# Gathering the edge pass's target features from a table instead of filling them by backward scans, and a 25th chunk of two tiles

## What was changed

The backward scans, the transposes and copies into YT in the GCN phase go. The prelude computes one more column of indices per tile, `whole`: the table row in which the last slot of each slot's segment is stored. The edge pass gathers by it straight into YT (98 further indirect DMAs), turns each chunk by four TensorE transposes (`td`) and writes it back to YT by one ScalarE copy (`dT`), ahead of the source rows' transposes (`tv`), which wait for `dT`. In the edge pass and in the hops the transposes, matrix products, scans and ScalarE copies of the 25th chunk cover its two tiles with edges only, and in the hops its row operations too. The layer phase has one buffer less of one kind (`LR` 4 to 3). The due times of the stream's ticks in the GCN phase no longer count the 60 us allowed for the scans.

```diff
 def gcn_graph(stream, lengths):
...
-            g.add("t", q, "pe", 0.5, due, [("xn", q)])
-            g.add("hh", q, "act", 0.6, due, [("t", q)])
-    for j in range(NCH):
-        due = begin[3] + j * fix / NCH
-        g.add("mk", j, "dve", 0.69, due, [("hh", 3 * NCH - 1 - j), ("fx", j - 2)])
-        g.add("fx", j, "dve", 1.27, due, [("mk", j), ("fx", j - 1)])
-    stream_graph(g, stream, even_due(begin[3] + fix, stream.ticks, STREAM_LEAD))
+    stream_graph(g, stream, even_due(begin[3], stream.ticks, STREAM_LEAD))
...
-                steps.mark("fx", dve.tensor_tensor_scan(
-                    YT[:, span_of(c)][:, ::-1], follows[:, c * CH + 1:(c + 1) * CH + 1][:, ::-1], kept[j % 2][:, ::-1],
-                    before, ALU.mult, ALU.add))
...
 def edge_graph(stream, length):
     g = Graph()
     for q in range(NCH):
-        due = q * length / NCH
+        due, part = q * length / NCH, filled(q) / CH
+        for t in tiles_in(q):
+            g.add(f"gd{t}", q, "pool", 1.3, due - 14, [("td", q - EV)], 2.5)
         for t in tiles_in(q):
             g.add(f"gv{t}", q, "pool", 1.3, due - 10, [("tv", q - EV)], 2.5)
...
-        g.add("tv", q, "pe", 0.5, due, [(f"gv{tiles_in(q)[-1]}", q), ("xa", q - 4)])
+        g.add("td", q, "pe", 0.5 * part, due, [(f"gd{tiles_in(q)[-1]}", q), ("xa", q - 4)])
+        g.add("dT", q, "act", 0.6 * part, due, [("td", q)])
+        g.add("tv", q, "pe", 0.5 * part, due, [(f"gv{tiles_in(q)[-1]}", q), ("dT", q)])
...
+            def gather_whole(q, t):
+                if t == 0:
+                    wait(pool, "td", q - EV)
+                k = q * TPC + t
+                pool.indirect_dma_start(YT[:, span_of(q, t, D)], None, table,
+                                        bass.IndirectOffsetOnAxis(g["whole"][:, k:k + 1], 0),
+                                        bounds_check=slots, oob_is_err=False).then_inc(d_in[q % EV], 16)
...
+                "td": turn("td", landed_whole, lambda q: YT[:, span_of(q)]),
...
+                "dT": step("dT", "td", lambda q: YT[:, span_of(q)], ACT.Identity),
...
 # hop_passes
             def turn(q, src):
-                for t in range(TPC):
+                for t in tiles_in(q % NCH):
...
-                steps.mark("run", dve.tensor_tensor_scan(agg[q % HA][:], follows[:, span_of(q % NCH)], bank(q)[:], before,
+                n = filled(q % NCH)
+                steps.mark("run", dve.tensor_tensor_scan(agg[q % HA][:, 0:n], follows[:, span_of(q % NCH, 0, n)],
+                                                         bank(q)[:, 0:n], before,
                                                          ALU.mult, ALU.add))
```

Seven small VectorE operations on the index rows, one more transpose and one more column copy in the prelude make `whole`:

```diff
+                whole = out_r[:, 6, :]
+                linked(dve.tensor_scalar(end_i[:], l_idx[:], -1.0, None, ALU.add))
+                linked(dve.tensor_scalar(part_i[:], end_i[:], P - 1, 2, ALU.bitwise_and, ALU.logical_shift_left))
+                linked(dve.tensor_copy(whole, part_i[:]))
+                linked(dve.tensor_scalar(part_i[:], end_i[:], 7, TPC - 1, ALU.logical_shift_right, ALU.bitwise_and))
+                linked(dve.tensor_tensor(whole, whole, part_i[:], ALU.add))
+                linked(dve.tensor_scalar(part_i[:], end_i[:], (1 << 14) - CH, None, ALU.bitwise_and))
+                linked(dve.tensor_tensor(whole, whole, part_i[:], ALU.add))
```

More of the change, by code:

```diff
@@ L209, in edge_table_tiles @@
         g[name] = sb("g_" + name, [P, NT], F32)
-    for name in ("dst", "last", "row", "tap"):
+    for name in ("dst", "last", "row", "tap", "whole"):
         g[name] = sb("g_" + name, [P, NT], I32)
@@ L788, in tiles_in, with filled @@
     return [t for t in range(TPC) if (c * TPC + t) * P < E]
+def filled(c):
+    return len(tiles_in(c)) * P
 def arrived(q, n):
@@ L929, in prelude_graph @@
     g.add("t2", 0, "pe", 0.3, due, [("cy", 0)])
-    g.add("dg", 0, "dve", 2.5, due, [("t2", 0)])
+    g.add("dg", 0, "dve", 4.3, due, [("t2", 0)])
     g.add("is", 0, "sp", 0.06, due, [("dg", 0)], 2.6)
@@ L977, in prelude @@
         first, last, f_idx, l_idx, far = (sb(n, [NT, P]) for n in ("first", "last", "f_idx", "l_idx", "far"))
-        out_r, out_c, inv_r = sb("out_r", [NT, 6, P]), sb("out_c", [P, 6, NT]), sb("inv_r", [NT, P])
+        out_r, out_c, inv_r = sb("out_r", [NT, 7, P]), sb("out_c", [P, 7, NT]), sb("inv_r", [NT, P])
+        end_i, part_i = sb("end_i", [NT, P], I32), sb("part_i", [NT, P], I32)
         row_f, row_l, carry_f, carry_l = (sb(n, [1, P + 1]) for n in ("row_f", "row_l", "carry_f", "carry_l"))
@@ L1125, in turn_rows @@
                 wait(pe, "dg", 0)
-                for k in range(6):
+                for k in range(7):
                     ins = pe.transpose(ps[k // 4][:, k % 4 * P:k % 4 * P + NT], out_r[:, k, :], w["ident"][0:NT, 0:NT])
@@ L1280, in slot_columns @@
                 linked(dve.tensor_copy(out_c[:, 0:4, :], ps[0][:].rearrange("p (k l) -> p k l", k=4)[:, :, 0:NT]))
[L1281 removed]
+                linked(dve.tensor_copy(out_c[:, 4:7, :], ps[1][:].rearrange("p (k l) -> p k l", k=4)[:, 0:3, 0:NT]))
                 dve.tensor_copy(g["row"][:], out_c[:, 1, :])
@@ L1285, in slot_columns @@
                 dve.tensor_copy(g["tap"][:], out_c[:, 5, :])
+                dve.tensor_copy(g["whole"][:], out_c[:, 6, :])
                 dve.tensor_copy(deg[:, 0, :], out_c[:, 2, :])
@@ L1410 @@
 SX, SN = 6, 3
-LV, LM, LA, LE, LX, LR = 6, 4, 4, 4, SX, 4
+LV, LM, LA, LE, LX, LR = 6, 4, 4, 4, SX, 3
 STREAM_LEAD = 6.0
@@ L1679, with gcn_graph @@
 GV, GO, GA, GB, GR, GX, GE = 6, 4, 3, 4, 4, 4, 4
-def gcn_graph(stream, lengths, fix):
+def gcn_graph(stream, lengths):
     g = Graph()
     begin = [sum(lengths[:k]) for k in range(5)]
-    last = lambda q: (("su", "ub", "hh")[q // NCH], q) if q >= 0 else None
+    last = lambda q: (("su", "ub", "x")[q // NCH], q) if q >= 0 else None
     for q in range(3 * NCH):
@@ L1711, in gcn_graph @@
         else:
-            g.add("tT", q, "act", 0.7, due, [("z", q), ("t", q - GE), ("store", q - GE)])
+            g.add("tT", q, "act", 0.7, due, [("z", q), ("store", q - GE)])
             g.add("tx", q, "pe", 0.5, due, [("tT", q)])
@@ L1737, in gcn_passes @@
         bU, bA, rows = sb("bU", GB, [P, P]), sb("bA", GB, [P, P]), sb("rows", GR, [P, P])
-        xr, ex, kept = sb("xr", GX, [P, CH]), sb("ex", GE, [P, CH]), sb("kept", 2, [P, CH])
+        xr, ex = sb("xr", GX, [P, CH]), sb("ex", GE, [P, CH])
         norm = Norm(nc, ctx, "gcn", 5)
@@ L1742, in gcn_passes @@
         stream = stream_of(nc, ctx, "gcn")
-        steps = stream.steps = Steps(nc, ctx, "gcn", gcn_graph(stream, lengths, fix).order())
+        steps = stream.steps = Steps(nc, ctx, "gcn", gcn_graph(stream, lengths).order())
         v_in, o_in, row_out = sems("v_in", GV), sems("o_in", GO), sems("row_out", GR)
@@ L1821, in turn_rows @@
                 if q >= 4:
-                    wait(pe, ("su", "ub", "hh")[(q - 4) // NCH], q - 4)
+                    wait(pe, ("su", "ub", "x")[(q - 4) // NCH], q - 4)
                 for t in range(TPC):
@@ L1849, in turn_x @@
                 steps.mark("tx", turn(q, ex[q % NCH % GE]))
[L1851 to L1855, removed]
+            steps.run({"tv": turn_rows, "tr": turn_sums, "tu": turn_u, "z": product, "tx": turn_x,
                        **stream_tensor(pe, stream)})
@@ L1933, in add_x @@
                                                          op0=ALU.mult, op1=ALU.add))
[L1935 to L1947, removed]
-                steps.mark("fx", dve.tensor_tensor_scan(
-                    YT[:, span_of(c)][:, ::-1], follows[:, c * CH + 1:(c + 1) * CH + 1][:, ::-1], kept[j % 2][:, ::-1],
-                    before, ALU.mult, ALU.add))
             dve.memset(agg[GA - 1][:, CH - 1:CH], 0.0).then_inc(zeroed, 1)
             dve.wait_ge(zeroed, 1)
-            steps.run({"run": run_on, "su": add_own, "u": scale, "ub": add_bias, "row": row, "x": add_x, "mk": last_only,
-                       "fx": fill, **norm.vector(dve, steps, lambda q: xr[(q - Q3) % GX], lambda q: wait(dve, "x", q)),
+            steps.run({"run": run_on, "su": add_own, "u": scale, "ub": add_bias, "row": row, "x": add_x,
+                       **norm.vector(dve, steps, lambda q: xr[(q - Q3) % GX], lambda q: wait(dve, "x", q)),
                        **stream_vector(dve, stream)})
@@ new lines, in edge_graph @@
+        g.add("vT", q, "act", 0.6 * part, due, [("tv", q), ("mb", q - EH)])
+        g.add("ma", q, "pe", 1.75 * part, due, [("vT", q)])
+        g.add("qa", q, "act", 0.7 * part, due, [("ma", q), ("up", q - EA)])
+        g.add("mb", q, "pe", 1.75 * part, due, [("qa", q)])
+        g.add("qb", q, "act", 0.7 * part, due, [("mb", q)])
+        g.add("mc", q, "pe", 1.75 * part, due, [("qb", q)])
+        g.add("qc", q, "act", 0.7 * part, due, [("mc", q), ("nb", q - EB)])
+        g.add("md", q, "pe", 1.75 * part, due, [("qc", q)])
@@ L1984, in edge_graph @@
+        g.add("qd", q, "act", 0.7 * part, due, [("md", q), ("tx", q - EB)])
```

(53 more changed lines are left out.)

21 lines of the change are left out of this document (3 added, 18 removed).

## The program it belongs to

```python
# layer 3: messages from both ends of each edge, averaged per target node
row, col = (edge_index[0], edge_index[1])
msg_in = concatenate([node_features[row], node_features[col]], axis=-1)
h = relu(msg_in @ Wm1 + bm1)
h = relu(h @ Wm2 + bm2)
messages = h @ Wm3 + bm3
agg = segment_sum(messages, col) / clip(count, 1.0)[:, None]
upd = relu(concatenate([node_features, agg], axis=-1) @ Wn1 + bn1) @ Wn2 + bn2
return node_features + upd

# layer 4: ten hops
for _ in range(10):
    msgs = (h * norm)[src]
    h = segment_sum(msgs, dst) * norm * 0.9 + h0 * 0.1
```

## Baseline

| | |
|---|---|
| median of 3 runs | 4025.48 us (4023.62 to 4029.68) |
| the profiled execution | 4020.26 us, span 4018.4 us |
| mean granted TensorE clock | 0.9 |
| PE busy | 3134.9 us (78%) |
| DVE (VectorE) busy | 2937.9 us (73%) |
| ACT (ScalarE) busy | 2555.2 us (64%) |
| POOL (GpSimd) busy | 2483.4 us (62%) |

### Profiler output for the unedited kernel

How to read it: one execution, slowest core, us unless ns; L and a number is a source line. 1 busy time by engine, 2 the same in 40 slices (tenths; PEclk the granted TensorE clock), 3 DMA queues, 4 the chain that set the end, 5 groups by cost and what they waited for, 6 DMA issues and landing times. The chain is left out here.

```text
span 4018.4 us, 53995 instructions
## 1 busy us (share of the span) xinstructions
PE 3134.9 (78%) x14556; PEld 1865.7 (46%) x14556; DVE 2937.9 (73%) x9357; ACT 2555.2 (64%) x5201; POOL 2483.4 (62%) x2392
## 2 busy tenths in 40 slices
PE   5788977689988977888399977887888787878730
PEld 1455544445555644556244434445555444445420
DVE  6877879566767868878734448888888888888850
ACT  0577866987777646777344436776776776776620
POOL 1788742886766857668233217667667667657666
PEclk8999988889999988899699989999989998999865
DMA  2234354344544532225223323333333333333321
GB/s 67 70 100 108 106 187 160 130 158 142 160 142 147 172 102 58 58 74 158 79 91 112 101 73 121 108 107 124 105 104 123 107 109 121 106 105 120 92 76 41
DMA packets 277344, 444.19 MB, mean 111 GB/s; under 512 B 68133, under 2 KB 105175, under 8 KB 276786
## 3 DMA queue, kind: packets, MB, share of 16 engines
q1 hardware_dynamic: 204850, 321.10, 23.6%
q0 software_dynamic: 72192, 119.64, 11.2%
HBM read 222.39 MB, written 219.37 MB: 110 GB/s over the span
## 5 line engine op out<-in xcount | busy, mean ns | idle before, releaser
L2270 POOL DMA_INDIRECT hop_V<-hop_table,g_row x980 | 994.5, 1015 | 489.9 <-issue 293.8
L1509 POOL DMA_INDIRECT layer_V<-table,g_row x294 | 302.3, 1028 | 136.7 <-issue 84.7
L1805 POOL DMA_INDIRECT gcn_V<-table,g_row x294 | 301.9, 1027 | 121.2 <-issue 97.8
L2318 DVE TENSOR_TENSOR_SCAN hop_agg<-g_follows,hop_agg,hop_ps 128x512 f32<-128x512 uint8 x250 | 316.9, 1268 | 26.9 <-PE hop_ps L2293 26.3
L2331 DVE SCALAR_TENSOR_TENSOR hop_rows<-hop_ps,g_mix,YT 128x128 f32<-128x128 f32 x1000 | 277.7, 340 | 70.5 <-PE hop_ps L2293 69.7
L641 ACT ACTIVATE all_A_xn<-all_A_x,all_L_nm,all_L_rs 128x128 f32<-128x128 f32 x492 | 202.0, 483 | 135.2 <-DVE all_L_nm L734 133.9
L2293 PE MATMUL hop_ps<-w_ident,hop_V 128*128 128x128 f32 x1000 | 171.2, 301 | 130.2 <-DMA hop_V<-hop_table,g_row 130.1
L641 ACT ACTIVATE all_D_xn<-all_C_out,all_L_nm,all_L_rs 128x128 f32<-128x128 f32 x492 | 201.4, 483 | 18.0 <-DVE all_L_nm L734 17.8
L2293 PEld LDWEIGHTS hop_ps<-w_ident,hop_V 128*128 128x128 f32 x1000 | 124.8, 153 | 184.5 <-DMA hop_V<-hop_table,g_row 169.5
L2293 PE MATMUL hop_ps<-w_ident,hop_agg 128*128 128x128 f32 x1000 | 172.3, 301 | 48.3 <-DVE hop_agg L2318 48.0
L641 ACT ACTIVATE all_E_o<-all_D_out,all_L_nm,all_L_rs 128x128 f32<-128x128 f32 x492 | 201.7, 487 | 11.4 <-DVE all_L_nm L734 11.4
(11 more groups left out here) (559 smaller groups left out, 9613.0 us busy)
## 6 DMA issues: line engine op xcount, KB each, us to landing
hop_table<-hop_rows SPq DMA_DIRECT2D x225, 256.0 KB
layer_mean<-mean SPq DMA_DIRECT2D x100, 256.0 KB
all_A_x<-in_x SPq DMA_DIRECT2D x98, 256.0 KB, 2.7
out<-all_E_o SPq DMA_DIRECT2D x98, 256.0 KB
table<-pre_all_tap SPq DMA_DIRECT2D x75, 256.0 KB
table<-layer_em SPq DMA_DIRECT2D x75, 256.0 KB, 2.7
hop_V<-hop_table,g_row POOLq DMA_INDIRECT x980
xd<-layer_sx SPq DMA_DIRECT2D x50, 256.0 KB, 2.4
```

The source lines that it names most:

```text
L1509: pool.indirect_dma_start(V[q % LV][:, t * D:(t + 1) * D], None, T[l], bass.IndirectOffsetOnAxis(index[:, k:k + 1], 0), bounds_check=slots ...
L1805: pool.indirect_dma_start(V[q % GV][:, t * HG:(t + 1) * HG], None, T[4 + p], bass.IndirectOffsetOnAxis(g["row"][:, k:k + 1], 0), bounds_ch ...
L2270: pool.indirect_dma_start(V[q % HV][:, t * D:(t + 1) * D], None, table(p), bass.IndirectOffsetOnAxis(g["row"][:, k:k + 1], 0), bounds_chec ...
L2318: steps.mark("run", dve.tensor_tensor_scan(agg[q % HA][:], follows[:, span_of(q % NCH)], bank(q)[:], before, ALU.mult, ALU.add))
```

## On the chip

The edit saved 0.86% of the run time.

The changed kernel took 3992.21 us (median of 4 runs, 3985.86 to 3995.08) where the kernel before took 4027.58 us beside it: a ratio of 0.9914, 95% interval 0.9902 to 0.9925, so 35 us or 0.9% faster. Timed again on another occasion it took 3995.56 us against 4023.67 us, a ratio of 0.9931 (0.9915 to 0.9947), or 28 us. The profiled executions stand 25.4 us apart (spans of 4018.4 and 3993.0 us); the kernel before ran from 4015 to 4036 us over all its executions.

A forecast was written before the change was run, and what follows sets the result against it. Scans were taken as alone on the path, the edge pass as bound by TensorE. Sum: -45 + 14 - 7 + 8 - 13 + 2 = -41 us, giving 3984 us, range 3970 to 4001.

The forecast's parts named there:

- main term: Between the third GCN pass and the edge pass: removing the scans, where only VectorE works, takes 45 us off the path.
- the fixed orders: Whole kernel: other fixed orders of the stream may move the time by ten us either way; no term in the sum.
- the further gathers and turns: Edge pass: together charged 22 us, 14 for the transposes of 98 tiles and 8 for the start.
- TensorE's turns: Edge pass: further transposes of 98 tiles cost what those of the sources do, 13.7 us, all on the path.
- the start: Edge pass: first chunk waits for eight gathers, not four, and one more turn and copy; first chunks overlap less; 8 us charged.
- the pass stays bound by TensorE: Middle of the edge pass: TensorE is the bound, busy 50.00 of 50 us, with ScalarE at 23 and GpSimd at 18.
- the slower case: Further gathers starve TensorE in the edge pass and the stream's order lengthens each hop some 4 us: about 4035 us; slower 0.02.
- half a chunk of the edge pass: Edge pass: half of a chunk's products falls away on TensorE, giving about 7 us back.
- the hops: Wait for each hop's last store: halved scan, row operations and turns save 1.7 us per hop, 15 in all; 13 taken.
- The prelude: Prelude: the further index work costs 2 us.

## Review

### Why the prediction held in its main term, and where its others were wrong

The forecast was 3984 us, 41 us less than before, with a range of 3970 to 4001; the kernel took 3992.2 us, 35 us less.

**The main cause.** The backward scans were alone on the path between the last GCN pass and the edge pass, and their removal is what makes the kernel faster. With the scans left out of the kernel before, and nothing else changed, it took 3980.4 us against 4027.1, 46.7 us less (28 to 54), and the GCN phase 457.8 us against 503.3. The forecast took 45 us off for them, from the scans' 47 us and a landing of the last stores some 3 us after the last normalisation; the phase gave 45.5. That it came so near is in part luck. From the end of the last normalisation to the edge phase 50.4 us became 7.5, which is 42.9; the rest was spread between executions. A change of phase costs more than the landing of the stores: in every kernel without the scans it took 7.5 to 7.7 us from the last normalisation's end, and with them all but 1.5 us of it was hidden.

**Missed: what the new due times do to the GCN passes.** The forecast let the fixed orders move the time by ten either way and took no term for it. With the scans gone, the due times of the stream's 15 ticks were spread over 450 us and not 510, and the stream's work moved forward, out of the third pass and to the ends of the first two. These grew from 140.4 and 142.2 us to 146.6 and 147.3, since their last row stores came later and the next pass's gathers wait for them: in the two waits TensorE worked on the stream for 24.5 us, against 12.3 before. With the old due times put back into the changed kernel they took 140.7 and 142.7 us, and the GCN phase 459.8 us against 471.8: the 12 us are a quarter of what the scans gave. It could have been read from the diff, where the divisor of the due times changes, together with the fact that no work of the stream stood in the 49 us that the scans took. Still, putting them back gains nothing as a whole (3994.7 against 3995.6 us, timed turn about): in that build each of the 980 gathers of the hops takes 1007 ns and not 997, which makes 9.8 us, and the hop phase is 7.8 and 10.4 us longer.

**Wrong in size: the edge pass.** The forecast charged 22 us for the further gathers and turns, 14 for TensorE's turns and 8 for the start. Against the kernel before with a narrow 25th chunk (its two tiles with edges alone) and without them, they cost 11.8 us: 407.1 against 418.9 us, of which 4.6 at the start and 8.1 in the middle, and 0.9 came back at the end. Two sizes were off. At the start the forecast's mechanism was right, as the first product waits for eight gathers and one more turn and copy, and starts 18.5 us after the phase's start where it stood at 12.4 to 12.5. But the further turns need only four of the gathers and fall into the wait for the other four, and by the first scan only 4.6 of the 6 us are left (35.1 against 30.6). The forecast had 8. And the turns' busy time of 13.7 us was charged in full. In the whole phase TensorE was busy 393.2 us against 382.0, which is 11.2 more, and 3.2 of that fell in the start, where they were charged a second time, with 6.3 in the middle and 1.7 at the end. That the pass stays bound by TensorE was right: it was busy 357.8 of 360.4 us in the middle, with GpSimd's work doubled from 100 to 202 us beside it, and the slower case, a TensorE starved by the gathers, did not come.

**Right: half a chunk of the edge pass.** 7 us were forecast, and the edge phase fell from 413.4 to 407.1 us by the narrow chunk alone.

**Wrong: the hops.** 13 us were forecast from halving the last chunk's scan, turns and row operations in nine waits for the last store. From the first gather of the first hop to that of the tenth, four profiles with a narrow chunk (and the gather of 997 ns) took 1333.6 to 1333.8 us, and two with the full one 1342.7 and 1338.7 us: 7 us by their means, half of the forecast. The tenth hop took 3 us more with the narrow chunk (144.2 to 146.8 us against 142.3 and 143.0), for which the forecast had nothing and whose cause is open; 4 us are left. GpSimd's waits for the last stores in the changed kernel, which were 184.1 us in nine before:

```profile
  POOL hop_V L2277: 173.2, 9
```

The premise that failed is that the halved operations follow one on the other there. In nine hops the shorter scan and row operation saved 9.5 us (0.55 and 0.51 us in each hop), somewhat less than their halves. But the last chunk's scan now starts later after the hop's last gather: 104.0 to 106.0 us in nine hops, in these four profiles, against 97.2 and 96.5 us with the full one, though its turn is shorter. Between the turn and the scan VectorE is busy for 69.3 of 73.5 us in the changed kernel, 39 of them with the stream; before it was 62.2 of 64.1 us, 30 of them with the stream. So the scan waits for its place in VectorE's fixed order, and more of the stream's work now stands ahead of it. Behind the scan 75.4 and 73.0 us fell to 62.0 to 62.9. The waits for the store came out shorter by 9 us in nine by the means (173.1 to 174.4 against 184.1 and 181.0), and the rest of these hops gave 2 us of it back.

In single hops the loss can lie elsewhere. The timeline of the end of the first hop, before and changed, with the last chunk's turn, its row operation, and the next hop's first gather:

```profile
2530.47 0.60 PE L2293 MATMUL hop_ps<-w_ident,hop_agg 128*128 128x128 f32 x4
...
2537.92 1.11 DVE L2331 SCALAR_TENSOR_TENSOR hop_rows<-hop_ps,g_mix,YT 128x128 f32<-128x128 f32 x4
...
2541.79 1.00 POOL L2270 DMA_INDIRECT hop_V<-hop_table,g_row  x1 [16.84 <-DMA hop_table<-hop_rows]
```

```profile
2509.07 0.38 PE L2300 MATMUL hop_ps<-w_ident,hop_agg 128*128 128x128 f32 x2
...
2518.27 0.61 DVE L2340 SCALAR_TENSOR_TENSOR hop_rows<-hop_ps,g_mix,YT 128x128 f32<-128x128 f32 x2
...
2521.97 0.99 POOL L2277 DMA_INDIRECT hop_V<-hop_table,g_row  x1 [17.81 <-DMA hop_table<-hop_rows]
```

Here the row operation does not wait for the turn but for its place in VectorE's fixed order, behind the stream's work: 6.9 us after the turn's end before, 8.8 us after it in the changed kernel. The turn and the operation became shorter by 0.2 and 0.5 us, and the gap took it back; this hop's wait for the store is even longer, 17.81 against 16.84 us. Over nine hops this gap is the same (14.0 and 13.8 us), so it is not where the forecast's hops were lost as a whole. That such places exist was there to be seen in the timeline before, where the VectorE work between the two lines is the stream's.

**The prelude** cost 5.7 us and not 2 (699.5 against 693.9 us at the first gather of the layer phase). Putting the scheduler's old estimate of the index step back left 697.6 us there, but the GCN phase's first gather then stood at 1479.7 us, against 1485.6 in the changed kernel and 1479.1 before. So the loss is gone by the end of the layer phase with the seven operations still in place. One profile shows it, and it points to the fixed order and not to the operations. The layer phase took 782.1 us in it, with one buffer less, against 785.3 before: nothing speaks for a cost of that buffer, for which the forecast had no term.

**The sum.** The two profiled executions are 25 us apart, and the medians of the two timings 35 and 28 us; the terms can be compared with the profiles only. Against the forecast's 41 us there are missing 13.5 us in the GCN phase (11.2 ahead of the last normalisation and 2.3 in the change of phase), 7 in the hops, and 4 in the prelude and the layers; on the other side the edge pass was charged 9.5 us too much. So the total came out nearer than its terms, as errors of both signs stood in it.

### What to carry to other kernels

A stretch in which one engine works and the others stand still is the surest thing that a profile can price: its length from the first start to the last end, less what else must land before the barrier. What must land is not all that comes after it: a change of phase has a length of its own, here 7.5 to 7.7 us, that a long tail on one engine hides. Behind it, price each later stage by what its last instruction waits for, and where the order of an engine is fixed at build time, ask which work stands between that instruction and the one before it: what halving an operation gives can be lost again at the next one that waits for its place, and not for its data. And when a removal also changes a number that a scheduler divides by, that is a second change, to be read and priced by itself.

### What the runs showed of the hardware that was not expected

The time of one indirect gather on GpSimd has two levels in the same code: 991 or 992 ns at least and 997 in the median over 980 gathers in six profiles of five kernels, and 1002 and 1007 in both profiles of the kernel whose stream has the old due times in an earlier phase. The level is that of a phase and a build, not of an execution: in the same two profiles the 294 gathers of the GCN phase took 997 ns in the median, as in all others. The busy time of the gathers in the first nine hops shows it, the changed kernel first (second occasion, both):

```profile
L2277 POOL DMA_INDIRECT hop_V<-hop_table,g_row x892 | 904.2, 1014 | 453.4 <-issue 285.7 <-DMA hop_table<-hop_rows 153.0 <-POOLq L51 11.1
```

```profile
L2277 POOL DMA_INDIRECT hop_V<-hop_table,g_row x890 | 912.3, 1025 | 452.1 <-issue 287.9 <-DMA hop_table<-hop_rows 151.0 <-POOLq L51 11.1
```

What sets the level stays open. The Trainium skill, page Perfetto Trace Analysis, section "DMA Instruction — SWDGE (GPSIMD)", says that the reported end of such an instruction is where the last of GpSimd's processors has written its descriptors, not where the data has moved. By that rule the 10 ns would be GpSimd's own work on the descriptors, and not the traffic of the stores and loads beside it; the traces agree so far as the minimum moved by as much as the median, where traffic could be expected to be felt by some gathers and not by all.

Two executions of one kernel differ by more than small changes are worth: the kernel before ran from 4015.4 to 4034.3 us within one timing. Single phases repeated better, 418.9 and 418.6 us for the edge phase and 471.8 and 470.1 us for the GCN phase in the changed kernel's two profiles, so a change of a few microseconds in one phase can be told in the profiles where the medians can't. The spread of each phase has to be looked at first: the first nine hops took 1342.7 and 1338.7 us in two kernels with the same hops.
